# Where six weight conversions stand in the queue, and how the weights lie in memory

## The diff under test

On the host, each weight is reordered by `pairs`: of every 256 rows, row p and row 128 + p now lie side by side. A partition then reads two rows of the matrix, 8 KB, in one run where it read two runs of 4 KB; what each slot and each `wb` holds is as before. Only the four matrices of the first prelude are still read in runs of 4 KB, now in two transfers for each former one (`rows=1`). The conversions of expert 10 are issued at the start of p3, behind the prelude's row stores and ahead of the first gathers; those of experts 4 and 8 between the gathers of expert 0 and those of expert 1.

```diff
--- before.py
+++ after.py
@@ -38,7 +38,8 @@
 ZW = D // 2 + NE
 MID = {4: "s2", 9: "s3"}
 
-CONV_1, CONV_A, CONV_3, DIRECT = (12,), (0, 1, 2, 3, 5, 6, 7, 9, 13), (4, 8, 10), (11, 14)
+CONV_1, CONV_A, CONV_3, DIRECT = (12,), (0, 1, 2, 3, 5, 6, 7, 9, 13), (10,), (11, 14)
+CONV_M = (4, 8)
 
 C_ID, C_UP, C_IO, C_ON = 0, 128, 256, 384
 F_IO, F_VAL, F_INV, F_PIX, F_EPS = 0, 15, 32, 49, 50
@@ -312,8 +313,8 @@
         def convert(g, e, m, c0, cn):
 
             W = (eW1, eW2)[m]
-            g.dma_start(wb[e, m].rearrange("p (c n) -> p c n", n=D)[:, c0:c0 + cn, :],
-                        W[e].rearrange("(c p) n -> p c n", p=P)[:, c0:c0 + cn, :]
+            g.dma_start(wb[e, m].rearrange("p (i n) -> p i n", n=2 * D)[:, c0 // 2:(c0 + cn) // 2, :],
+                        W[e].rearrange("(i p t) n -> p i (t n)", p=P, t=2)[:, c0 // 2:(c0 + cn) // 2, :]
                         ).then_inc(*cvt[e].up("end", 16))
 
         def load_wb(sy, tag):
@@ -337,7 +338,7 @@
             sy.dma_start(wb[NE, m - 1], wslot(("p1", "s", m)).rearrange("p c n -> p (c n)")
                          ).then_inc(*swst[m - 1].up("end", 16))
 
-        def issue_w(g, tag, src, parts=(0, 1, 2, 3)):
+        def issue_w(g, tag, src, parts=(0, 1, 2, 3), rows=2):
             u = units[tag]
             if parts[0] == 0:
                 if before[u] in (units[("p1", "s", 1)], units[("p1", "s", 2)]):
@@ -346,9 +347,11 @@
                     s, key = last_user[before[u]]
                     g.wait_ge(*s.at(key))
             for k in parts:
-                g.dma_start(wslot(tag)[:, 2 * k:2 * k + 2, :],
-                            src.rearrange("(c p) n -> p c n", p=P)[:, 2 * k:2 * k + 2, :]
-                            ).then_inc(*wl[slot[u]].up(u, 16))
+                to = wslot(tag).rearrange("p c n -> p (c n)")
+                rows_of = src.rearrange("(i p t) n -> p i (t n)", p=P, t=2)[:, k]
+                for t in range(0, 2, rows):
+                    g.dma_start(to[:, D * (2 * k + t):D * (2 * k + t + rows)],
+                                rows_of[:, D * t:D * (t + rows)]).then_inc(*wl[slot[u]].up(u, 16))
 
 
         def ffn(ps, nch, early, cap, zd, Yd, nblk, subs, load_x, first_w, converted, next_w, split):
@@ -1172,14 +1175,13 @@
                 for n, (tag, W) in enumerate(first_w):
                     if load_x:
                         g.wait_ge(*xs[(0, 2, 4, 4)[n]].at("x"))
-                    issue_w(g, tag, W)
+                    issue_w(g, tag, W, rows=1 if load_x else 2)
                 if not load_x:
                     for j in range(nch - nz, nch):
                         g.wait_ge(*zst[j % nz].at((ps, j)))
-                if load_x:
-                    for e in converted:
-                        for m in range(2):
-                            convert(g, e, m, 0, DC)
+                for e in converted:
+                    for m in range(2):
+                        convert(g, e, m, 0, DC)
                 four = [0, 1, 2, 3]
                 if load_x:
                     gather(0, four)
@@ -1202,10 +1204,10 @@
                 else:
                     gather(main[0], four)
                     gather(rest[0], [0])
-                    gather(main[1], four)
-                    for e in converted:
+                    for e in CONV_M:
                         for m in range(2):
                             convert(g, e, m, 0, DC)
+                    gather(main[1], four)
                     g.wait_ge(*outs.at("base"))
                     for e in range(NE):
                         i, k = main[e], rest[e]
@@ -1243,7 +1245,8 @@
                             if e:
                                 g.wait_ge(*fbm2.at((ps, e - 1, nch - 1, 1)))
                             for m, W in ((2, eW1), (3, eW2)):
-                                g.dma_start(ring[:, m], W[e].rearrange("(c p) n -> p c n", p=P)
+                                g.dma_start(ring[:, m].rearrange("p (i t) n -> p i (t n)", t=2),
+                                            W[e].rearrange("(i p t) n -> p i (t n)", p=P, t=2)
                                             ).then_inc(*fbw.up((ps, e), 16))
 
                     @blk.sync
@@ -1896,23 +1899,28 @@
     def cols(b):
         return np.asarray(b, f).reshape(DC, P).T
 
+    def pairs(W):
+        W = np.asarray(W, f)
+        V = W.reshape(W.shape[:-2] + (DC // 2, 2, P, D))
+        return np.ascontiguousarray(np.swapaxes(V, -3, -2)).reshape(W.shape)
+
     eb1 = np.asarray(L0_ffn_eb1, f).reshape(NE, DC, P).transpose(2, 1, 0)
     common = {
-        "WqT": np.ascontiguousarray(np.asarray(L0_attn_Wq, f).T),
-        "WkT": np.ascontiguousarray(np.asarray(L0_attn_Wk, f).T),
-        "WvT": np.ascontiguousarray(np.asarray(L0_attn_Wv, f).T),
-        "WoT": np.ascontiguousarray(np.asarray(L0_attn_Wo, f).T),
+        "WqT": pairs(np.asarray(L0_attn_Wq, f).T),
+        "WkT": pairs(np.asarray(L0_attn_Wk, f).T),
+        "WvT": pairs(np.asarray(L0_attn_Wv, f).T),
+        "WoT": pairs(np.asarray(L0_attn_Wo, f).T),
         "colb": np.ascontiguousarray(np.concatenate(
             [cols(L0_attn_bq), cols(L0_attn_bk), cols(L0_ffn_sb1)], axis=1)),
         "bv": np.asarray(L0_attn_bv, f).reshape(1, D),
         "bo": np.asarray(L0_attn_bo, f).reshape(1, D),
         "rW": np.asarray(L0_ffn_router_W, f),
         "rbias": np.asarray(L0_ffn_router_b, f),
-        "sW1": np.asarray(L0_ffn_sW1, f),
-        "sW2": np.asarray(L0_ffn_sW2, f),
+        "sW1": pairs(L0_ffn_sW1),
+        "sW2": pairs(L0_ffn_sW2),
         "sb2": np.asarray(L0_ffn_sb2, f).reshape(1, D),
-        "eW1": np.asarray(L0_ffn_eW1, f),
-        "eW2": np.asarray(L0_ffn_eW2, f),
+        "eW1": pairs(L0_ffn_eW1),
+        "eW2": pairs(L0_ffn_eW2),
         "eb1": np.ascontiguousarray(eb1.reshape(P, DC * NE)),
         "eb2": np.asarray(L0_ffn_eb2, f),
     }
```

## The program it belongs to

```python
x = x + 0.5 * ffn(layernorm(x))
x = x + attn(layernorm(x))        # 16 heads, each token sees 32 to either side
x = x + 0.5 * ffn(layernorm(x))

def ffn(xt):                      # E = 15 experts, top 3
    shared = relu(xt @ sW1 + sb1) @ sW2 + sb2
    top_p, top_i = top_k(softmax(xt @ router_W + router_b), 3)
    h  = relu(einsum('nd,edh->neh', xt, eW1) + eb1)
    ye = einsum('neh,ehd->ned', h, eW2) + eb2
    return shared + einsum('ned,ne->nd', ye, cw)   # cw: top_p at top_i, 0 elsewhere
```

## Where the time went without the edit

| | |
|---|---|
| time, median of 3 runs | 2073.12 us (2069.41 to 2079.04) |
| the profiled execution | 2084.22 us |
| its span, slowest core (0) | 2082.7 us; all cores 2015.7 to 2082.7 |
| TensorE busy | 1652.0 us (79%) |
| mean share of the 16 DMA engines | q0 (software) 66.3%, q1 18.1% |
| packets of q0 | 101568, 215.68 MB |
| casting loads into slots, m<-eW | 136 of 512 KB, 16.3 us each to landing |
| conversions wb<-eW in attention | 72 of 512 KB, 11.2 us |
| conversions wb<-eW elsewhere | 8 of 2048 KB, 99.9 us |
| gathers, L1153 | 135 |

### Profiler output for the unedited kernel

The page is one execution under the profiler, slowest core; times in us unless marked ns, Lnnn a source line. Parts: engine busy times, 40 slices in busy tenths (PEclk is TensorE's granted clock), DMA queues, the critical chain, the costliest instruction groups (busy, mean ns, idle before and its releaser), DMA issues. The chain is left out here.

```text
span 2082.7 us, 29993 instructions; the slowest of 8 cores (2015.7 to 2082.7 us)
## 1 busy us (share of the span) xinstructions
PE 1652.0 (79%) x10031; PEld 827.6 (40%) x10206; DVE 644.6 (31%) x1282; ACT 746.7 (36%) x1555; POOL 600.9 (29%) x574
## 2 busy tenths in 40 slices
PE   1778999999999816888889977798502899987986
PEld 0434444444444303444455534333201444443443
DVE  4272121222221253445543343743100222211212
ACT  2512233233233112566776764122200333432332
POOL 3003222232232052444533340001200453433432
PEclk9987899999999957999999989999755999998998
DMA  9998999999999984599897899227999988859774
GB/s 246 222 114 142 206 199 223 199 191 232 221 199 216 201 204 126 121 147 138 140 115 95 104 185 142 49 88 217 197 109 119 222 201 208 219 111 199 180 139 70
DMA packets 127292, 346.48 MB, mean 166 GB/s; under 512 B 20234, under 2 KB 20490, under 8 KB 122772
## 3 DMA queue, kind: packets, MB, share of 16 engines
q0 software_dynamic: 101568, 215.68, 66.3%
q1 hardware_dynamic: 23364, 119.93, 18.1%
q10 hardware_dynamic: 2192, 8.65, 1.3%
HBM read 415.30 MB, written 146.53 MB: 270 GB/s over the span
## 5 line engine op out<-in xcount | busy, mean ns | idle before, releaser
L576 PE MATMUL bk<-m,m 128*128 128x512 bf16 (+1 forms) x2012 | 444.6, 379 | 30.1 <-ACT m L730 9.3
L594 PE MATMUL bk<-m,m 128*128 128x512 bf16 x1794 | 433.0, 391 | 13.1 <-DVE m L1063 9.2
L1153 POOL DMA_INDIRECT m<-zd,m x135 | 142.6, 1056 | 654.7 <-issue 280.0
L576 PEld LDWEIGHTS bk<-m,m 128*128 128x128 bf16 x2048 | 196.2, 100 | 267.1 <-issue 74.2
L1066 DVE TENSOR_SCALAR m<-bk,m 128x512 f32<-128x512 f32 x150 | 109.1, 749 | 527.0 <-PE bk L594 527.0
L594 PEld LDWEIGHTS bk<-m,m 128*128 128x128 bf16 x1856 | 181.3, 100 | 218.2 <-issue 52.1
L730 ACT ACTIVATE m<-bk,m 128x512 bf16<-128x512 f32 (+1 forms) x256 | 169.3, 667 | 252.4 <-PE bk L576 250.2
L704 PE MATMUL bk<-m,m 128*128 128x128 bf16 x1080 | 87.0, 228 | 144.6 <-DMA m<-zd,m 142.5
L802 ACT COPY m<-bk 128x1024 bf16<-128x1024 bf16 x135 | 136.2, 1010 | 151.0 <-PE bk L704 151.0
L349 POOL DMA_DIRECT2D m<-eW x136 | 99.2, 743 | 288.6 <-PE bk L576 167.6
L1161 POOL DMA_INDIRECT out<-m,m x75 | 119.4, 1592 | 154.8 <-DMA out<-m,m 60.5
(11 more groups left out here) (162 smaller groups left out, 1609.2 us busy)
## 6 DMA issues: line engine op xcount, KB each, us to landing
m<-eW POOLq DMA_DIRECT2D x136, 512.0 KB, 16.3
m<-wb SPq DMA_DIRECT2D x32, 2048.0 KB, 17.5
wb<-eW POOLq DMA_DIRECT2D x72, 512.0 KB, 11.2
Yd<-m SPq DMA_DIRECT2D x60, 512.0 KB, 8.4
wb<-eW POOLq DMA_DIRECT2D x8, 2048.0 KB, 99.9
m<-x ACTq DMA_DIRECT2D x4, 2048.0 KB, 22.8
zd<-m SPq DMA_DIRECT2D x32, 256.0 KB, 18.4
out<-m SPq DMA_DIRECT2D x16, 512.0 KB, 2.7
```

The source lines that it names most:

```text
L576: mm = pe.matmul(bank[2 + n % 2][:, 0:w], wt[:, c, dh * P:(dh + 1) * P], XT[:, c, 0:w] if subs[i][2] == 4 else XT5[:, c, :], start=(c == 0 ...
L594: mm = pe.matmul(ybank[q % 3], H[:, c, b * P:b * P + P], wt[:, c, 512 * n:512 * n + 512], start=(c == 0), stop=(c == DC - 1))
L1153: g.indirect_dma_start(xrow[h], None, zd, bass.IndirectOffsetOnAxis(ap=idx[:, b0 + b:b0 + b + 1], axis=0), bounds_check=last_row, oob_is_e ...
```

## Timing with the edit

The edit saved 4.2% of the run time.

The kernel after takes 1982.95 us (median of 4 runs, 1979.3 to 1984.26) against 2071.26 us before (median of 4 runs on the same chip, 2065.15 to 2079.04). The ratio is 0.958, 95% interval 0.9552 to 0.9609. On another chip the pair gave 0.9575 (0.9513 to 0.9638). Times on different chips differ by 1%, so only ratios and waits are compared across chips. Medians are over all runs of a kernel, while the ratios leave disturbed runs out, so a ratio can differ from that of its two medians.

The account below looks back on a forecast made before the run. The prediction took the second expert stage, where the change acts, to wait for gathered rows, not TensorE. From 2073 us it took 77 for the hole and 9 for the paired rows: 1987 us, range 1955 to 2022.

Parts of the forecast that it names:

- The main cause: Second expert stage: the third expert's gathers are issued behind six weight conversions, so TensorE waits 107.6 us for rows.
- The price of one conversion: In the 109 us hole at 122 GB/s, one 2 MB conversion costs about 17 us of all sixteen engines.
- The idle stretch: Just ahead of the hole, transfer engines are idle: DMA share 0.13 from 1320 to 1376, 0.42 up to 1438.
- The hole left: After the move, late second-expert gathers and base stores slowed by sharing still leave TensorE a 30 us hole.
- the 15 us forecast for them: Second expert's gathers, issued at 1438 behind the moved conversions, land some 15 us after TensorE wants them, about 1456.
- The gain of 77 us: Second expert stage: the hole shrinks from 107 to 30 us, so the slowest core gains 77 us.
- The 9 us for the row pairs: Attention's tail and second prelude, where conversions leave a backlog: 8 KB reads, halving software-queue packets, may give about 9 us.
- the other term: Second expert stage: the 77 us gain from moving the conversions, the hole going from 107 to 30 us.
- The fear that the later experts would pay: First two experts' gathers pushed back by the old hole, later gathers slowed by larger bursts: about 2085 us; slower, chance 0.02.

## Afterwards

### Why the prediction was right in its sum, and where a step of it missed

A time of 1987 us was forecast, from 2073 us, and 1982.95 us measured. Step by step:

- **The main cause: six conversions in the queue ahead of the third expert's gathers.** It was read that TensorE's 107.6 us hole was the drain of those conversions, since gathers and conversions share one software queue in order. That is so. Moving them alone, with weights as before, took the kernel to 0.9734 of its time and the longest wait from 95 to 108 us (all cores) down to 42 to 47 us. Moving only expert 10's two, with the weights in pairs, took the wait to 57 to 65 us, some 20 us for each conversion. Changing only the runs took nothing (0.9994, 0.9962 to 1.0025).
- **The price of one conversion, 17 us, was a little low.** It came from the 122 GB/s of the hole, taken over its whole length, with the other transfers at its edges. Where conversions run alone the rate is 108 to 111 GB/s, so 18.9 us for 2.1 MB.
- **The idle stretch takes them.** It was argued that the DMA share of 0.13 and 0.42 ahead of the hole leaves room without touching TensorE. TensorE was busy for 55.7 us of the 62 us before and after, while the DMA share went from 0.42 to 0.98. That is so.
- **The hole left, put at 30 us, came out for the kernel as a whole, but the step gave it to the moved conversions alone.** In the kernel after, the second expert's rows were waited for by 18.8 to 27.3 us, more than the 15 us forecast for them. The base's stores did hold GpSimd for 44 us, behind which TensorE's next wait was only 6 us. The gain of 77 us that follows from 107 - 30 stands against 77 us measured in the mean of the cores between the second and the fourth expert's first gathers (159.0 to 81.6 us). But with the conversions moved and the weights as before, the hole was 42 to 47 us, and that stretch took 99.3 us: the move gave 60 of the 77 us, and 66 us from the second expert's gathers to the end. The other 17 us came with the weights in pairs, to which the step gave no part in the hole.
- **The 9 us for the row pairs failed in place and in reason.** The step said that 8 KB reads halve the software queue's packets and so drain the backlog of attention and of the second prelude sooner. The packets fell by 31%, not by half, and the backlog drains no faster: half the packets take the same 90 us for 10 MB. On one chip, the first gathers of the last stage start at 1344.5 us with pairs alone and at 1343.2 us with the new places and 4 KB runs, in the mean of the cores. What the pairs do is shift the sharing between the two queues while both are full. With only the last stage's conversions put back to 4 KB runs, the wait grew from 20 to 29 us to 42 to 52 us; from the second expert's gathers to the end it was worth 10 us in the mean of the cores, in the very hole that the other term had counted as settled, and the whole time did not resolve it (0.9575 against 0.9613, intervals overlapping). So the size of the term came out near by luck, and it showed only together with the new places. The sum owes something to luck too: the move was put 11 us too high (77 for 66), the pairs gave 10 us in the hole and not the 9 us ahead of it, and the mean span was 9 us shorter ahead of the second expert's gathers for a reason that no run shows.
- **The fear that the later experts would pay** (slower gathers behind the larger transfers) was small but not nothing: the stretch behind the fourth expert's first gather took 468.4 us before, 464 us with the rows in pairs alone, 462 us with the new places and 4 KB runs, and 469 to 470 us after.

With the new places, the larger packets made that last stretch 7 us longer (469.0 against 462.2 us on one chip). Longer waits for gathered rows are 4 of them (21.2 against 16.9 us); where the other 3 go is not settled.

### What to carry to other kernels

When an engine waits for a small gather, look at what stands ahead of it in the same queue: its bytes over the rate that the trace shows for them is about the length of the wait, and moving it to a stretch with a low DMA share cost the busy engine nothing here. Larger packets do not make a transfer that is already limited by its bytes faster; but while two queues are full they move engine time from the other queue to this one, which helps only if the urgent transfer is in this one. Check a second change by itself: here it gives nothing alone.

### What the runs showed of the hardware

Two queues that both had work were served packet for packet at either packet size: 1596 to 1527 with 4 KB reads and 1047 to 1050 with 8 KB reads in the same 50 us. The larger packets also cut what both queues together moved in that stretch, from 9.59 to 8.03 MB, as the conversions' queue took 78.6% of the engines' time instead of 47.1%, and conversions move 111 GB/s when alone. A cast from DRAM to DRAM ran at 108 to 111 GB/s of bf16 on all sixteen engines, at either packet size. TensorE's granted clock was 0.51, the lower of its two levels (1.2 of 2.4 GHz), in the 109 us hole of before, where TensorE was busy for 1.4 us, and 0.58 in the 27 us hole of after. It came back alike behind both: 0.58 from 1600 to 1605 us and 1.00 from 1605 to 1610 before (core 0), 0.60 from 1469 to 1475 and 1.00 from 1475 to 1480 after (core 2). So the mean clock over the span rose (core 2: 0.915 to 0.930) because the idle time at the low clock is shorter, and TensorE's work ran no faster for it: on core 2 the clock outside the hole was 0.93 ahead of it and 0.96 behind it before, and 0.93 and 0.95 after.
